# A Perceiver block on eight cores: context loaded in long runs, constant matrices made on GpSimd, and the preparation reordered

### What is the reference?

```python
Pn = rmsnorm(P, input_norm_w)                 # P: context, (8, 1601, 256)
k_proj = Pn @ Wk.T
v_proj = Pn @ Wv.T
for _ in range(3):
    sn = rmsnorm(slots, slot_norm_w)          # slots start as layernorm(x), (8, 64, 256)
    q_proj = sn @ Wq.T
    scores = einsum('bkd,bmd->bkm', q_proj, k_proj) * 256 ** -0.5
    attn = softmax(scores, axis=-2)
    attn = attn / (sum(attn, axis=-1, keepdims=True) + 1e-6)
    updates = einsum('bkm,bmd->bkd', attn, v_proj)
    slots = gru_cell(updates, slots, wih, whh, bih, bhh)
...
x = x + cross_attention(layernorm(x), context)
x = x + self_attention(layernorm(x))          # 16 heads, positions by running gates
x = x + experts(layernorm(x))                 # 8 experts, the best 2 of each row
```

### Which lines change?

- The context comes from memory already padded to 129 elements, so each partition's part of a load is one run of 4,128 bytes on both sides, where it was 512-byte pieces.
- The identity and the average matrix are no longer loaded: GpSimd makes them with two fills and three selects. VectorE takes over GpSimd's other early fills. The ranks of the experts travel with another small load.
- The input norm's scales arrive as one row and TensorE spreads them over the partitions by a product with ones; before, a load repeated the row 128 times.
- The state's layer norm, turn and squares stand before the fold of Wq and Wk; the query's scale is spread before the context's turns.
- The casts, squares and remainders of the context are put in another order, and the split of the GRU's state weights and one scaling of attention weights move behind the update.

```diff
-        X = arena1[:, 0:MT * C * (P + 1)].rearrange("p (t c n) -> p t c n", t=MT, c=C)
+        ROW = C * (P + 1)
+        X = arena1[:, 0:MT * ROW].rearrange("p (t c n) -> p t c n", t=MT, c=C)
...
+        IW = bank[:, 5, 0:D]
...
             sp.dma_start(x_in[:], d["x"]).then_inc(in_x, 16)
-            sp.dma_start(const[:], d["const"]).then_inc(in_const, 16)
             for k, (t0, t1) in enumerate(loads):
-                sp.dma_start(X[:, t0:t1, :, 0:P], d["ctx_main"][:, t0:t1]).then_inc(in_X[k], 16)
+                sp.dma_start(arena1[:, t0 * ROW:t1 * ROW], d["ctx_main"][:, t0 * ROW:t1 * ROW]).then_inc(in_X[k], 16)
...
-            pool.memset(idle16[:], 0.0).then_inc(idle_made, 1)
-            pool.memset(X[:, MR], 0.0).then_inc(tail_clear, 1)
-
-            pool.wait_ge(tail_clear, 1)
-            pool.memset(X[EMPTY:EMPTY + 1, MR, :, P:P + 1], 1e-6 * N * 1e-6 ** 0.5).then_inc(tail_clear, 1)
-
-            pool.wait_ge(tail_clear, 2)
-            pool.memset(minus_half[:], -0.5).then_inc(pool_made, 1)
-            pool.memset(ones[:], 1.0).then_inc(pool_made, 1)
-            pool.memset(one_down[:], -1.0).then_inc(pool_made, 1)
-            pool.memset(restart[:], -FAR).then_inc(pool_made, 1)
-            pool.wait_ge(pool_made, 4)
-            pool.memset(one_down[:, :, 0:1], -FAR).then_inc(pool_made, 1)
-            pool.memset(restart[:, :, 0:1], 1.0).then_inc(pool_made, 1)
+            pool.memset(ones[:], 1.0).then_inc(ones_made, 1)
+            pool.memset(avg, 0.0).then_inc(zeros_made, 1)
+            pool.wait_ge(ones_made, 1)
+            pool.affine_select(ident, ones[:], [[-1, P]], ALU.is_equal, 0.0, base=0,
+                               channel_multiplier=1).then_inc(ident_made, 1)
+
+            same_token = avg.rearrange("p (c n) -> p c n", n=N)
+            pool.wait_ge(zeros_made, 1)
+            pool.affine_select(same_token, same_token, [[0, P // N], [-1, N]], ALU.not_equal, 1.0 / (P // N), base=0,
+                               channel_multiplier=1).then_inc(avg_part, 1)
+            pool.wait_ge(avg_part, 1)
+            pool.affine_select(same_token, same_token, [[0, P // N], [-1, N]], ALU.not_equal, 1.0 / (P // N), base=-N,
+                               channel_multiplier=1).then_inc(avg_made, 1)
...
+            pool.wait_ge(tables_made, 1)
             ln_scale(0)
 
-            for c in range(C):
+            def low_folded(c):
                 pool.wait_ge(A_hi, c + 1)
                 pool.tensor_tensor(A16[:, 1, c], A32[:, c], A16[:, 0, c], ALU.subtract).then_inc(A_lo, 1)
+
             def square_pair(k, t0):
 
                 for i in range(ST):
@@ -379,12 +382,14 @@
                 pool.tensor_tensor(rr[:], rinv[:, t0:t1].unsqueeze(2).broadcast_to([P, t1 - t0, N]),
                                    rb[:].unsqueeze(1).broadcast_to([P, t1 - t0, N]), ALU.mult).then_inc(rr_done, 1)
 
-            pool.wait_ge(in_X[0], 16)
-            square_pair(0, ST)
             for s in range(ITERS):
                 pool.wait_ge(ms_read, s + 1)
                 pool.tensor_tensor(hr[0:N], hms[0:N], minus_half[0:N, 0:1], ALU.pow).then_inc(hr_ready, 1)
                 if s == 0:
+                    low_folded(0)
+                    low_folded(1)
+                    pool.wait_ge(in_X[0], 16)
+                    square_pair(0, ST)
...
+            act.dma_start(at["wqk"], d["wqk"]).then_inc(in_wqk, 16)
+            act.dma_start(iw_one[:], d["iw_row"]).then_inc(in_iw, 16)
             act.dma_start(cols[:], d["cols"]).then_inc(in_cols, 16)
-            act.dma_start(at["wqk"], d["wqk"]).then_inc(in_wqk, 16)
-            act.dma_start(iw_row[:], d["iw_row"].broadcast_to([P, D])).then_inc(in_iw, 16)
...
-            for c in range(C):
+            def high_folded(c):
                 act.wait_ge(A_scaled, c + 1)
                 act.activation(A16[:, 0, c], A32[:, c], ACT.Copy).then_inc(A_hi, 1)
 
@@ -480,27 +485,30 @@
             for s in range(ITERS):
                 square_state(s)
                 if s == 0:
+                    high_folded(0)
+                    high_folded(1)
+                    take_rb(s)
                     act.wait_ge(in_X[0], 16)
                     high_context(0)
+                    high_context(1)
+                    high_query(s)
                     square_rows(0, 2)
-                    high_context(1)
                     high_context(2)
+                    high_context(3)
                     act.wait_ge(in_X[1], 16)
-                    square_rows(TA // 2, TA // 2 + 1)
-                high_query(s)
-                if s == 0:
-                    square_rows(TA // 2 + 1, TA // 2 + 2)
-                    high_context(3)
-                take_rb(s)
-                if s == 0:
+                    square_rows(TA // 2, TA // 2 + 2)
+                    high_context(4)
+                    high_context(5)
                     square_rows(TA // 2 + 2, TA)
-                    for g in range(4, len(pairs)):
-                        high_context(g)
+                    high_context(6)
                     act.wait_ge(in_X[2], 16)
                     square_rows(TA, MT - ST)
-                elif s == 1:
+                else:
+                    high_query(s)
+                    take_rb(s)
+                if s == 1:
                     high_weights(0)
-                else:
+                elif s == 2:
                     scale_weights(C)
 
                 exponentials(s, 0)
...
-                    for c in range(C):
-                        high_hh(c)
-                    scale_weights(0)
...
+                if s == 0:
+                    high_hh(0)
 
                 act.wait_ge(r_full, s + 1)
                 act.activation(rz[:, 0:C], R.rearrange("p (c n) -> p c n", n=N), ACT.Tanh,
                                scale=0.5 / WS).then_inc(r_tanh, 1)
+                if s == 0:
+                    scale_weights(0)
                 act.wait_ge(z_full, s + 1)
                 act.activation(rz[:, C:2 * C], Z.rearrange("p (c n) -> p c n", n=N), ACT.Tanh,
                                scale=0.5 / WS).then_inc(z_tanh, 1)
                 act.wait_ge(n_sum, s + 1)
                 act.activation(new[:], cand[:], ACT.Tanh, scale=1.0 / WS).then_inc(n_tanh, 1)
+                if s == 0:
+                    high_hh(1)
...
-            idle(2, 13)
-            pe.wait_ge(in_const, 16)
+            idle(2, 6)
+            pe.wait_ge(avg_made, 1)
             ln_means(0)
-            pe.wait_ge(in_wqk, 16)
-
-            for c in range(C):
+            idle(2, 3)
+            pe.wait_ge(ident_made, 1)
+            ln_turn(0)
+            idle(2, 3)
+
+            def fold_query(c):
+
+                pe.wait_ge(in_wqk, 16)
                 for o in range(C):
                     last = pe.matmul(bank[:, c, 0:D], wqk[:, 0, o, c * P:(c + 1) * P], wqk[:, 1, o],
                                      start=(o == 0), stop=(o == C - 1))
                 last.then_inc(A_full, 1)
-            ln_turn(0)
+
+            def spread_input_scale():
+
+                pe.wait_ge(ones_made, 1)
+                pe.wait_ge(in_iw, 16)
+                pe.matmul(IW, ones[0:1], iw_one[:], start=True, stop=True).then_inc(iw_spread, 1)
...
             for s in range(ITERS):
-                if s == 0:
-                    idle(7, 2)
-                    for g in range(EARLY - 1):
+                state_squares(s)
+                if s == 0:
+                    idle(2, 2)
+                    fold_query(0)
+                    spread_input_scale()
+                    fold_query(1)
+                    spread_scale(s)
+                    for g in range(2):
                         turn_context(g)
-                    idle(7, 2)
-                    turn_context(EARLY - 1)
-                if s:
-                    state_squares(s)
                 query(s, HIGH, h16_hi)
-                if s == 0:
-                    state_squares(s)
                 query(s, LOW, h16_lo)
                 if s == 0:
+                    turn_context(2)
                     turn_context(3)
-                    spread_scale(s)
+                    scores(s, 0)
                     turn_context(4)
-                    scores(s, 0)
                     turn_context(5)
                     scores(s, 1)
                     turn_context(6)
...
+            dve.memset(idle16[:], 0.0).then_inc(idle_made, 1)
+            dve.memset(X[:, MR], 0.0).then_inc(tail_clear, 1)
+            dve.memset(minus_half[:], -0.5).then_inc(tables_made, 1)
+
+            dve.wait_ge(tail_clear, 1)
+            dve.memset(X[EMPTY:EMPTY + 1, MR, :, P:P + 1], 1e-6 * N * 1e-6 ** 0.5).then_inc(tail_clear, 1)
+            dve.memset(one_down[:], -1.0).then_inc(tables_made, 1)
+            dve.memset(restart[:], -FAR).then_inc(tables_made, 1)
+            dve.wait_ge(tables_made, 3)
+            dve.memset(one_down[:, :, 0:1], -FAR).then_inc(tables_made, 1)
```

(106 more changed lines are left out.)

### What does the profiler show before the change?

How to read it: one execution, slowest core, us unless ns; L and a number is a source line. 1 busy time by engine, 2 the same in 40 slices (tenths; PEclk the granted TensorE clock), 3 DMA queues, 4 the chain that set the end, 5 groups by cost and what they waited for, 6 DMA issues and landing times.

```text
span 126.8 us, 3234 instructions; the slowest of 8 cores (125.5 to 126.8 us)
## 1 busy us (share of the span) xinstructions
PE 111.7 (88%) x1303; PEld 71.0 (56%) x1303; DVE 71.5 (56%) x249; ACT 55.8 (44%) x177; POOL 22.3 (18%) x34
## 2 busy tenths in 40 slices
PE   5939998998988779797998999949889999999992
PEld 2327675667948656496763593417374324555571
DVE  0114799799557952659646229999724583322310
ACT  3001897999325991359950225260530124222220
POOL 7002756300003049120480100000001000000000
PEclk9995999999999999999999999999999999999999
DMA  2798999998799999930002999999100000000000
GB/s 31 153 216 216 241 282 324 295 318 298 232 355 333 310 327 330 349 133 0 5 0 101 274 287 317 310 289 349 71 0 0 5 0 0 0 0 0 8 0 21
DMA packets 7757, 21.49 MB, mean 169 GB/s; under 512 B 957, under 2 KB 4799, under 8 KB 6335
## 3 DMA queue, kind: packets, MB, share of 16 engines
q1 hardware_dynamic: 7311, 20.63, 52.6%
q10 hardware_dynamic: 432, 0.66, 2.5%
HBM read 21.22 MB, written 0.07 MB: 168 GB/s over the span
## 4 chain that ended last, share of the span: by engine, by line
PE 39%; issue 25%; DVE 21%; DMA 10%; ACT 1%; SPq 1%; POOLq 0%; POOL 0%; DVEq 0%
PE bank L947 11%; DMA arena<-in_ctx_main 10%; PE bank L964 6%; PE bank L621 5%; PE bank L769 4%; PE bank L628 3%; DVE e L1109 3%; PE bank L955 2%; PE bank L661 2%; DVE e L1062 2%; DVE mx L1068 2%; DVE arena L1194 1%; PE bank L737 1%; DVE arena L1238 1%; DVE rw L1104 1%
## 5 line engine op out<-in xcount | busy, mean ns | idle before, releaser
L628 PE MATMUL bank<-idle 128*128 128x512 f16 x110 | 29.5, 405 | 3.4 <-DVE arena L1349 1.7
L628 PEld LDWEIGHTS bank<-idle 128*128 128x128 f16 x110 | 10.8, 106 | 16.1 <-issue 4.6
L469 ACT ACTIVATE e<-e,shift,rinv 128x64 f32<-128x64 f32 x31 | 13.2, 428 | 1.6 <-DVE shift L1075 1.6
L769 PE MATMUL bank<-arena,e 128*64 128x129 f32 x156 | 10.2, 277 | 2.9 <-DVE e L1109 2.1
L769 PEld LDWEIGHTS bank<-arena,e 128*64 128x64 f32 x156 | 8.5, 136 | 4.4 <-DVE e L1109 3.1
L355 POOL TENSOR_TENSOR aqk<-aqk 128x1024 f16<-128x1024 f32 x4 | 8.4, 2130 | 12.4 <-ACT aqk L461 6.3
L605 ACT ACTIVATE arena<-bank 128x256 f32<-128x256 f32 x8 | 3.1, 384 | 15.4 <-PE bank L947 15.4
L1423 DVE SCALAR_TENSOR_TENSOR arena<-arena,bank 128x256 f32<-128x256 f32 x8 | 3.4, 419 | 10.7 <-ACT arena L605 10.7
L621 PE MATMUL bank<-q,arena 128*128 128x64 f16 x234 | 8.0, 193 | 0.7 <-ACT q L445 0.7
L348 POOL TENSOR_TENSOR ln_r<-ln_var,minus_half 128x1 f32<-128x1 f32 x3 | 1.7, 558 | 37.3 <-DVE ln_var L1006 37.3
L621 PEld LDWEIGHTS bank<-q,arena 128*128 128x128 f16 x234 | 7.4, 98 | 1.4 <-ACT q L445 1.0
(11 more groups left out here) (195 smaller groups left out, 221.1 us busy)
## 6 DMA issues: line engine op xcount, KB each, us to landing
gu_early<-in_gu SPq DMA_DIRECT2D x4, 1024.0 KB, 23.0
aqk<-in_aqk SPq DMA_DIRECT2D x1, 2048.0 KB, 16.2
dn_early<-in_dn SPq DMA_DIRECT2D x4, 512.0 KB, 24.2
aqk<-in_gu SPq DMA_DIRECT2D x2, 1024.0 KB, 10.9
arena<-in_gu SPq DMA_DIRECT2D x2, 1024.0 KB, 13.7
arena<-in_ctx_main SPq DMA_DIRECT2D x3, 512.0 KB, 12.5
av<-in_av SPq DMA_DIRECT2D x1, 1024.0 KB, 19.2
wo<-in_wo SPq DMA_DIRECT2D x1, 1024.0 KB, 21.3
```

Source lines behind the costliest of these rows:

```text
L469: ins = act.activation(e32[:, t], e32[:, t], ACT.Exp, scale=rinv[:, t:t + 1], bias=shift[:, t:t + 1], accum_out=sm[:, t:t + 1])
L628: pe.matmul(bank[:, b, :], idle16[:, 0:P], idle16[:], start=True, stop=True)
L769: last = pe.matmul(U[c * N:(c + 1) * N], e32[:, t], X[:, t, c], start=(t == 0), stop=(t == MT - 1))
```

### How fast was the old version?

| | before |
|---|---|
| time, median of 3 runs | 129.54 us (128.95 to 137.34) |
| profiled execution: time; span of its slowest core | 128.89 us; 126.8 us |
| busy in the span: PE, DVE, ACT, POOL | 88%, 56%, 44%, 18% |
| HBM read; mean over the span | 21.22 MB; 168 GB/s |
| chain that ended last: PE, issue, DVE, DMA | 39%, 25%, 21%, 10% |
| of that chain: DMA of the context | 10% |

### Did it help?

Run time went up by 2.0%.

The changed kernel takes 132.0 us (median; 131.0 to 133.19) where the kernel before takes 129.25 beside it. The ratio is 1.0199, with a 95% interval of 1.0146 to 1.0251: slower, by about as much as a gain had been forecast. Times here are medians of all executions, and ratios compare executions in the faster of the chip's two states alone, so a ratio can differ a little from the quotient of two medians.

A forecast was written before the change was run, and what follows sets the result against it. Until the first query product the kernel was taken as bound by arrivals, with later work only reordered. Starting that product at about 12.1 instead of 15.17 us gains 3.1: 129.5 - 3.1 = 126.4 us, range 124.9 to 128.2.

The forecast's parts named there:

- a gain had been forecast: Whole kernel: 129.5 - 3.1 = 126.4 us; faster by over 2% was given 0.62.
- The failed step: Before the first query product: two folds and input-scale spread take about 2.5 us at full clock, ending near 10.5.
- The risk of half clock: Slow GpSimd selects (2 to 3 us each), fold ends after 15, kernel 131 us; slower by over 2%: 0.05.
- The second failed step: Kernel start: identity and average ready before x's statistics at 3.56; norm, turn and squares run from there to about 8.
- The forecast that context and query weights land between 6 and 10 us: Early loads: with context runs going from 512 to 4,128 bytes, context and query weights land between 6 and 10 us.
- The forecast "near 12": The first query product starts near 12 us, where it started at 15.17.
- the forecast of 12.1: First query product at about 12.1 us instead of 15.17, the source of the 3.1 us gain.
- the 1.6 from 10.5 to 12.1: Between folds and first query product: scaling 0.48, GpSimd's subtraction 0.67, and a cast between them.
- as forecast: Behind the first iteration all is untouched; moved casts of state weights fit gaps behind the update and cost nothing.
- the 3.1 us: Gain of the whole change: the first query product's move from 15.17 to about 12.1, taken off 129.5 us.

### Why was the prediction wrong?

**Main cause of the slowdown: TensorE ran the fold of Wq and Wk, and the steps before it, at half rate.** The changed kernel took 132.0 us, 1.0199 times the kernel before. With six more matmuls of zeros in TensorE's waits, and nothing else altered, it took 128.7 us, 0.9957 times (0.9914 to 1.0000). The two folds then took 2.71 us on every core, where the changed kernel's took 2.71 to 5.07. The change had cut the zeros before the first means from 13 to 6 and left TensorE waiting for x: on the slowest core it was busy for 1.02 of the 4 us from 4 to 8, and the clock stood at 0.50, 1.2 GHz, from 8 to 16. That x was late does not by itself explain the half rate or the slowdown: with more zeros x was as late (5.12 us in the mean after 4.91), and with all large loads held until x had landed, so that its statistics began at 2.87, the two folds still took 2.81 to 5.24 and the kernel 1.0124 times the kernel before. The Trainium skill, page "TensorE: Matmul & The Clock Gate", section "What's actually happening", says that "the default state is throttled, and activity releases the throttle"; the traces agree, with folds of 1.03 and 1.13 us on every core where more zeros had kept TensorE busy, and of 1.91 and 2.08 on the slowest cores where they had not.

**The failed step: "The two folds and the spread of the input scales should take about 2.5 us at full clock".** Measured, they took 3.85 in the mean and 5.07 on the slowest cores. At full rate they take 2.71, so the size was nearly right and the rate was taken for granted. The 3.49 us that it was set against, the folds of the kernel before on its slowest core, were themselves partly at half rate: on five cores the same folds took 1.97 to 1.99, so most of the 1 us to be won there was the clock. The risk of half clock had been written down, but tied to slow selects on GpSimd. Those were fast: the three selects took 0.29 to 0.30 us each, and the average matrix was there at 2.15, long before x.

**The second failed step: that x's statistics would still end at 3.56.** x's own arrival was taken from the kernel before, where its statistics began at 3.05 on the slowest core. In the changed kernel x's statistics began at 3.58 to 6.25. With only the Wq/Wk load, and the two small loads behind it on its queue, held until x had landed, they began at 2.87 to 3.35, though the context was still issued right behind x; so it is Wq/Wk, moved to the front of ScalarE's queue and issued at 0.79 like x, that delays it. The Trainium skill, page "DMA: Bandwidth & Descriptors", section "Queues, rings and completion order", says that each DMA engine takes turns between the queues that have work, packet by packet; x's slower landing beside the other queue's load fits that, though no trace here shows the turns themselves.

**The arrival is shared, not removed.** The forecast that context and query weights land between 6 and 10 us was the term that carried the gain. In the changed kernel Wq/Wk, issued at 0.79 and 3.7 to 6.5 us on the way, landed at 4.5 to 7.3, and TensorE waited for neither there; the price was x. With the Wq/Wk load held until x was in, Wq/Wk came as late as 14.3 us and the kernel took 135.48 us. With the small load of norm weights put ahead of Wq/Wk on its queue again, and two more zeros, x was early (2.89 to 3.62), the folds were at full rate, and yet they waited for Wq/Wk until 8.8 to 10.1; the first query product came at 14.12 in the mean, 0.54 before that of the kernel before, and the ratio was 0.9925 (0.9876 to 0.9974). The forecast "near 12" was reached on no core of any kernel.

**Where the 2.8 us went that full rate alone did not bring.** With more zeros the mean first query product came at 14.90 against the forecast of 12.1. Of that, x's lateness is 2.1 (5.12 less 3.05), the folds 0.2 (2.71 less 2.5), and scaling, casts and turns behind them 0.5 (2.09 less the 1.6 from 10.5 to 12.1).

**What the slowest core does to it.** The metric takes the latest of eight arrivals. x's landing spread over 0.6 us before and over 2.7 us after, and with the norm first, x's lateness reaches the fold. The mean first query product lost 1.9 us, the latest 3.7 (19.03 less 15.31).

**What held.** From the first query product to the end the two kernels differ by 0.3 us (111.5 and 111.2), as forecast: taken together, the reordered casts, squares and remainders and the moved casts of the state weights cost nothing in the mean. The context left the slowest core's chain of waits. Its long runs, put alone into the kernel before, gave a ratio of 0.9959 (0.9923 to 0.9996), a gain barely clear of the noise; the 3.1 us had been forecast for the whole change.

**Overlooked by the forecast: the norm weights.** The change also moved their load of 8 KB from the first place on ScalarE's queue to the last, behind Wq/Wk, and it landed 8.3 to 11.6 us after its issue instead of 2.1 to 2.7. In the changed kernel only one core waited for it (0.59 us), but with the fold put before the turn again all eight did, 0.6 to 3.8 us. With this load first again no core did.

**Open.** An early x without a later Wq/Wk and without more zeros was not run, nor the fold before the turn at full rate, so the share of x and of the order in the slowdown is known from sums over traces alone. No kernel kept the early Wq/Wk, an early x and an early context at once, and it was not tried whether an order of the loads exists that does.

### What carries over to other kernels?

Before a matmul stage is priced at full rate, look at what TensorE does in the microseconds before it: a change that removes filler or adds a wait can double the stage behind it, as the folds here (5.07 and 2.71 us), and a few matmuls of zeros can win that back. Check, too, whether the row that a price is taken from was itself at full rate. A small load that heads the dependency chain should have the first slot to itself: here a large one issued at the same time on another queue made it late, by a different amount on each core, and a small one put behind the large one on its queue landed 8 us or more after its issue in the changed kernel. When the metric is the slowest of eight cores, a chain that starts at a scattered arrival is paid at its latest value.

### Hardware behaviour not expected

- The listed clock does not always show the rate. On core 6 of the changed kernel the clock is listed as 1.00 from 8 to 12 and from 12 to 16 us, and still the first fold took 1.91 us, and 1.13 came only with the second:

```profile
8.00:12.00 4.00, 3.49 (x12) 1.88 (x13) 1.41 (x6) 0.31 (x1) 0.55 (x1) 1.00 0.92 274
12.00:16.00 4.00, 4.00 (x14) 2.33 (x13) 1.47 (x4) 0.42 (x1) 0.01 (x1) 1.00 1.02 328
...
11.52 1.91 PE L664 MATMUL bank<-arena 128*128 128x256 f32 x4
14.34 1.13 PE L664 MATMUL bank<-arena 128*128 128x256 f32 x4
```

  With the fold put before the turn, and with Wq/Wk held until x had landed, seven and five of the eight cores list 1.00 through their folds and still took 5.2 us for them, as long as the cores of the second of these kernels that list 0.50. The duration of a known instruction is the safer clock.
- The first six matmuls of zeros of the changed kernel's slowest core took 0.46 us each (2.74 for 6) under a listed 1.00; the three behind the means took 0.27 each (0.81 for 3).
- With Wq/Wk held back until x had landed, but not the context, the 512 KB of Wq/Wk took 9.7 to 11.4 us from issue to landing, against 3.7 to 6.5 when issued together with x.
